# Float32 scores on four 64x64 quadrants of TensorE, and the probabilities turned before they are split

### Which function is being tuned?

```python
WS, HEADS, DH = 7, 4, 64
qk = einsum('bchw,oc->bohw', gn(x), qk_w)
v  = relu(einsum('bchw,oc->bohw', gn(x), v_w))
# per window of N = 49 tokens and per head, for both ways to cut windows
attn = softmax(einsum('bhnd,bhmd->bhnm', q, k) * DH ** -0.5, axis=-1)
o    = einsum('bhnm,bhmd->bhnd', attn, vv)
out  = x + o_remote + o_close
```

### What was edited?

- The scores of a window and a head become a float32 matmul of 64 rows by 64 columns. A window's two heads take two quadrants of TensorE's array, and windows with odd numbers take the other two; odd and even windows write to two PSUM banks.
- GpSimd's probabilities are turned in float32, by 64x64 matmuls, head by head, and alternate between two banks. Behind that, ScalarE copies the result to float16 (the high half) and VectorE subtracts (turned_low, the low half). p_hi on ScalarE and both p_lo on GpSimd are gone.
- Since the odd windows' heads lie exchanged, v_hi and v_lo are written exchanged too.
- VectorE's shift is in two instructions.
- The value projection has one bank, and waits for the v_lo of the step before.
- Lags are shortened, and settle, a weight load of the whole array, stands ahead of the scores and of the turn.
- The last normalization chunk moves from step 37 to 36.

```diff
@@ -53,15 +53,14 @@
 TILES = 2
 GROUP = NW * TOK
 STEPS = 32
-ZEROS = 14
+ZEROS = 12
 LAG_SCORES, LAG_MAX, LAG_SHIFT = 0, 0, 0
 LAG_EXP, LAG_SUM, LAG_DIVIDE = 1, 1, 2
-LAG_P = 3
 LAG_V = 3
-LAG_TURN, LAG_PT = 5, 5
-LAG_MIX, LAG_ADD = 6, 5
+LAG_TURN, LAG_PT, LAG_PTLOW = 4, 4, 4
+LAG_MIX, LAG_ADD = 5, 4
 LAG_Q, LAG_K = -2, -3
 FIRST = -3
 MOST = 6
...
@@ -107,7 +106,7 @@
         w_f = sb("w_f", [P, TILES, 768], F32)
         w_hi = sb("w_hi", [P, TILES, 768], F16)
         w_lo = sb("w_lo", [P, TILES, 768], F16)
-        select = sb("select", [P, TOK], F16)
+        select = sb("select", [P, TOK], F32)
         group_mean = sb("group_mean", [P, P], F32)
         smax = sb("smax", [P, 2, NW], F32)
...
@@ -115,9 +114,7 @@
         exps = sb("exps", [P, 2, GROUP], F32)
         sums = sb("sums", [P, 2, NW], F32)
         rsum = sb("rsum", [P, 2, NW], F32)
-        probs = sb("probs", [P, 2, GROUP], F32)
-        p_hi = sb("p_hi", [P, 2, NW, P], F16)
-        p_lo = sb("p_lo", [P, 2, NW, P], F16)
+        probs = sb("probs", [P, 2, GROUP + 16], F32)
         pt = sb("pt", [P, 2, 2, GROUP], F16)
         v_hi = sb("v_hi", [P, 2, NW, P], F16)
         v_lo = sb("v_lo", [P, 2, NW, P], F16)
...
@@ -139,10 +136,10 @@
         v_scale = inv_w[:, 1:2]
         half = sb("half", [P, TILES], F32)
-        ps_s = pb("ps_s", [P, 512])
+        ps_s = pb("ps_s", [P, 2, 512])
         ps_q = pb("ps_q", [P, 512])
         ps_k = pb("ps_k", [P, 512])
-        ps_v = [pb(f"ps_v{i}", [P, 512]) for i in range(2)]
+        ps_v = pb("ps_v", [P, 512])
         ps_t = pb("ps_t", [P, 2, 512])
         ps_o = pb("ps_o", [P, 512])
         ps_g = ps_k[:, 448:452]
...
@@ -235,6 +232,9 @@
         def by_window(a):
             return a.rearrange("p (w t) -> p w t", t=TOK)
+
+        def by_parity(a):
+            return a[:, :, 0:GROUP // 2].rearrange("p o (w t) -> p o w t", t=TOK)
         def by_row(a):
             return a.rearrange("p (w a b) -> p w a b", w=NW, b=WS)
...
@@ -250,7 +250,7 @@
-        FIRST_CHUNK, FIRST_K, LAST_CHUNK = 20, STEPS + LAG_K, 37
+        FIRST_CHUNK, FIRST_K, LAST_CHUNK = 20, STEPS + LAG_K, 36
         DOUBLE = 2 * (FIRST_K - FIRST_CHUNK)
         ORDER = [(FIRST_CHUNK + n // 2 if n < DOUBLE else
                   FIRST_K + (n - DOUBLE) * (LAST_CHUNK + 1 - FIRST_K) // (32 - DOUBLE),
...
@@ -319,6 +319,10 @@
                 mm(o, stat[0], mov[1], start=False, stop=False)
                 return mm(o, stat[1], mov[0], start=False, stop=last)
+            def settle():
+
+                nc.tensor.ldweights(w_hi[:, 0, 0:P], tile_position=(0, 0))
+
             def project(bank, dil, r, hp, col):
                 for c in range(TILES):
                     w = slice(col + P * hp, col + P * hp + P)
...
@@ -359,28 +363,35 @@
                 if not dil:
                     pe.wait_ge(s_kf, at.keys(g))
                 pe.wait_ge(s_shift, at.step(g - 1))
+                settle()
+                for j in range(NW // 2):
+                    for odd in range(2):
+                        w = 2 * j + odd
+                        for h in range(2):
+                            o, half = slice(64 * h, 64 * h + 64), 64 * (h ^ odd)
+                            f = mm(ps_s[half:half + 64, odd, j * TOK:j * TOK + TOK], q_f[o, g % 2, w, 64 * h:64 * h + 64],
+                                   tokens(k_f[o, hp, :], dil, r, w), start=True, stop=True)
+                f.then_inc(s_scores, 1)
+
+            def turn(at, g):
+                pe.wait_ge(s_norm, at.step(g))
+                pe.wait_ge(s_pt, at.step(g - 2))
+                settle()
                 for w in range(NW):
-                    f = mm(ps_s[:, w * TOK:w * TOK + TOK], q_f[:, g % 2, w, :], tokens(k_f[:, hp, :], dil, r, w),
-                           start=True, stop=True)
-                f.then_inc(s_scores, 1)
-
-            def turn(at, g):
-                pe.wait_ge(s_plo_b, at.step(g))
-                pe.wait_ge(s_pt, at.step(g - 1))
-                for k, part in enumerate((p_hi, p_lo)):
-                    for w in range(NW):
-                        f = mm(ps_t[:, k, w * TOK:w * TOK + TOK], part[:, g % 2, w, :], select[:],
-                               start=True, stop=True)
+                    for half in range(2):
+                        o = slice(64 * half, 64 * half + 64)
+                        f = mm(ps_t[o, g % 2, w * TOK:w * TOK + TOK], probs[o, g % 2, w * TOK:w * TOK + SLOT],
+                               select[o, :], start=True, stop=True)
                 f.then_inc(s_turn, 1)
             def values(at, g):
                 m, dil, r, hp = place(g)
-                pe.wait_ge(s_vlo, at.step(g - 2))
+                pe.wait_ge(s_vlo, at.step(g - 1))
                 cols = slice(512 + P * hp, 512 + P * hp + P)
                 for w in range(0, NW, 2):
                     for c in range(TILES):
                         at_w = slice((r * NW + w) * SLOT, (r * NW + w + 2) * SLOT)
-                        f = three(ps_v[g % 2][:, w * DH:w * DH + P], [a[:, dil, c, at_w] for a in (xn_hi, xn_lo)],
+                        f = three(ps_v[:, w * DH:w * DH + P], [a[:, dil, c, at_w] for a in (xn_hi, xn_lo)],
                                   (w_hi[:, c, cols], w_lo[:, c, cols]), c == 0, c == TILES - 1)
                 f.then_inc(s_v, 1)
...
@@ -451,21 +462,14 @@
                 act.wait_ge(s_xt, at.chunk(m, n))
                 copy(slotted(xn_hi[:, kind, t, :], r * NW * SLOT), by_window(xt[:, n % XT_BUFFERS, :])).then_inc(s_xhi, 1)
-            def p_part(at, g):
-
-                act.wait_ge(s_norm, at.step(g))
-                for h in range(2):
-                    o = slice(64 * h, 64 * h + 64)
-                    f = copy(slotted(p_hi[o, g % 2, 0, :], 64 * h, P), by_window(probs[o, g % 2, :]))
-                f.then_inc(s_phi, 1)
-
             def turned(at, g):
                 act.wait_ge(s_turn, at.step(g))
-                copy(pt[:, g % 2, :, :], ps_t[:, :, 0:GROUP]).then_inc(s_pt, 1)
+                copy(pt[:, g % 2, 0, :], ps_t[:, g % 2, 0:GROUP]).then_inc(s_pthi, 1)
             def exp(at, g):
                 act.wait_ge(s_shift, at.step(g))
+                act.wait_ge(s_norm, at.step(g - 2))
                 nc.scalar.activation(exps[:, g % 2, :], shifted[:, g % 2, :], ACT.Exp,
                                      scale=exp_scale[:, 0:1]).then_inc(s_exp, 1)
...
@@ -476,16 +480,15 @@
                 act.wait_ge(s_mix, at.step(g - 2))
                 for odd in range(2):
                     for h in range(2):
-                        src = ps_v[g % 2][64 * odd:64 * odd + 64, :].rearrange("p (j n) -> p j n", n=P)
-                        f = nc.scalar.activation(v_hi[64 * h:64 * h + 64, g % 2, odd::2, DH * h:DH * h + DH],
+                        half = 64 * (h ^ odd)
+                        src = ps_v[64 * odd:64 * odd + 64, :].rearrange("p (j n) -> p j n", n=P)
+                        f = nc.scalar.activation(v_hi[half:half + 64, g % 2, odd::2, DH * h:DH * h + DH],
                                                  src[:, :, DH * h:DH * h + DH], ACT.Relu)
                 f.then_inc(s_vhi, 1)
             def step(at, g, span=None):
                 if due(g - LAG_PT, span):
                     turned(at, g - LAG_PT)
-                if due(g - LAG_P, span):
-                    p_part(at, g - LAG_P)
                 if due(g - LAG_EXP, span):
                     exp(at, g - LAG_EXP)
                 if due(g - LAG_Q, span):
...
@@ -547,16 +550,22 @@
                 dve.wait_ge(s_var, at.image(m))
                 V.tensor_scalar(gstat[:, 1, :], ps_g[:, 2:4], GN_EPS, None, ALU.add).then_inc(s_gstat, 1)
+            def turned_low(at, g):
+                dve.wait_ge(s_pthi, at.step(g))
+                V.tensor_tensor(pt[:, g % 2, 1, :], ps_t[:, g % 2, 0:GROUP], pt[:, g % 2, 0, :],
+                                ALU.subtract).then_inc(s_pt, 1)
+
             def largest(at, g):
                 dve.wait_ge(s_scores, at.step(g))
-                V.tensor_reduce(smax[:, g % 2, :], by_window(ps_s[:, 0:GROUP]), axis=AX, op=ALU.max).then_inc(s_max, 1)
+                V.tensor_reduce(smax[:, g % 2, :].rearrange("p (j o) -> p o j", o=2), by_parity(ps_s), axis=AX, op=ALU.max).then_inc(s_max, 1)
             def shift(at, g):
                 dve.wait_ge(s_max, at.step(g))
-                V.tensor_tensor(by_window(shifted[:, g % 2, :]), by_window(ps_s[:, 0:GROUP]),
-                                smax[:, g % 2, :].unsqueeze(2).to_broadcast([P, NW, TOK]),
-                                ALU.subtract).then_inc(s_shift, 1)
+                for odd in range(2):
+                    f = V.tensor_tensor(by_window(shifted[:, g % 2, :])[:, odd::2, :], by_window(ps_s[:, odd, 0:GROUP // 2]),
+                                        smax[:, g % 2, odd::2].unsqueeze(2).to_broadcast([P, NW // 2, TOK]), ALU.subtract)
+                f.then_inc(s_shift, 1)
             def total(at, g):
                 dve.wait_ge(s_exp, at.step(g))
```

(63 more changed lines are left out.)

### What did one profiled run look like?

One profiled execution on the slowest core, in us unless ns is written; L12 is line 12 of the kernel. 1 busy time (PEld: TensorE's weight loads), 2 busy tenths in 40 slices (PEclk: granted clock), 3 DMA queues, 4 the chain that ended last, 5 costly groups with the idle time before them and its releaser, 6 DMA issues.

```text
span 6242.4 us, 222348 instructions
## 1 busy us (share of the span) xinstructions
PE 6125.2 (98%) x91594; PEld 5388.3 (86%) x91594; DVE 4969.5 (80%) x10995; ACT 5765.3 (92%) x11831; POOL 3654.6 (59%) x4206
## 2 busy tenths in 40 slices
PE   6999999999999999999999999999999999999999
PEld 5888888888888888888888888888888888888888
DVE  7888777887778877788877788777887778877787
ACT  6999999999999999999999999999999999999998
POOL 5655556655566555665555655556655566555565
PEclk9999999999999999999999999999999999999999
DMA  1101111001110011110111101111001111011110
GB/s 48 44 3 43 43 44 43 11 36 43 44 43 30 16 43 44 43 44 2 43 44 43 44 3 42 44 43 44 24 22 44 43 44 44 3 43 43 44 43 23
DMA packets 20684, 225.17 MB, mean 36 GB/s; under 512 B 2272, under 2 KB 2656, under 8 KB 2912
## 3 DMA queue, kind: packets, MB, share of 16 engines
q1 hardware_dynamic: 18720, 208.74, 8.4%
q10 hardware_dynamic: 832, 0.86, 0.0%
HBM read 106.84 MB, written 102.76 MB: 34 GB/s over the span
## 4 chain that ended last, share of the span: by engine, by line
PE 97%; issue 1%; ACT 1%; DMA 0%; DVE 0%; POOL 0%; ACTq 0%; POOLq 0%; DVEq 0%
PE ps_s L363 29%; PE ps_v L318 7%; PE ps_v L320 7%; PE ps_v L319 7%; PE ps_t L372 6%; PE ps_q L318 6%; PE ps_q L319 6%; PE ps_q L320 6%; PE ps_o L318 5%; PE ps_o L319 5%; PE ps_o L320 5%; PE ps_k L318 3%; PE ps_k L319 3%; PE ps_k L320 3%; DMA group_mean<-grp_dram 0%
## 5 line engine op out<-in xcount | busy, mean ns | idle before, releaser
L584 DVE SCALAR_TENSOR_TENSOR v_lo<-ps_v,v_hi 64x256 f16<-64x256 f32 x4108 | 1730.5, 421 | 497.6 <-ACT v_hi L480 453.6
L363 PE MATMUL ps_s<-k_f,q_f 128*128 128x49 f32 x16384 | 1996.3, 283 | 0.0
L363 PEld LDWEIGHTS ps_s<-k_f,q_f 128*128 128x128 f32 x16384 | 1910.1, 192 | 0.0
L480 ACT ACTIVATE v_hi<-ps_v 64x256 f16<-64x256 f32 x4108 | 1553.6, 378 | 154.3 <-PE ps_o L320 95.6
L695 POOL TENSOR_TENSOR xn_lo<-xt,xn_hi 128x392 f16<-128x392 f32 x1047 | 933.4, 913 | 1077.4 <-ACT xn_hi L434 1075.1
L711 POOL TENSOR_TENSOR p_lo<-probs,p_hi 64x392 f16<-64x392 f32 x1027 | 929.2, 905 | 1035.8 <-ACT p_hi L434 1022.9
L320 PE MATMUL ps_v<-w_hi,xn_lo 128*128 128x128 f16 x8216 | 1429.5, 219 | 4.8 <-issue 4.6
L319 PE MATMUL ps_v<-w_lo,xn_hi 128*128 128x128 f16 x8216 | 1428.6, 219 | 0.0
L318 PE MATMUL ps_v<-w_hi,xn_hi 128*128 128x128 f16 x8216 | 1427.7, 219 | 0.0
L434 ACT ACTIVATE q_f<-ps_q 64x392 f32<-64x392 f32 x2052 | 1018.2, 496 | 165.1 <-PE ps_q L320 143.9
L434 ACT ACTIVATE p_hi<-probs 64x392 f16<-64x392 f32 x2054 | 1094.2, 533 | 12.1
(11 more groups left out here) (67 smaller groups left out, 11494.5 us busy)
## 6 DMA issues: line engine op xcount, KB each, us to landing
img<-x_dram SPq DMA_DIRECT2D x66, 1568.0 KB, 8.9
out_dram<-img SPq DMA_DIRECT2D x64, 1568.0 KB, 6.1
w_f<-qk_wt_dram ACTq DMA_DIRECT2D x1, 512.0 KB, 11.8
w_f<-v_wt_dram ACTq DMA_DIRECT2D x1, 256.0 KB, 19.5
group_mean<-grp_dram ACTq DMA_DIRECT2D x1, 64.0 KB, 19.0
select<-sel_dram ACTq DMA_DIRECT2D x1, 12.2 KB, 15.1
```

Of the source, the lines that this page charges most:

```text
L363: f = mm(ps_s[:, w * TOK:w * TOK + TOK], q_f[:, g % 2, w, :], tokens(k_f[:, hp, :], dil, r, w), start=True, stop=True)
L480: f = nc.scalar.activation(v_hi[64 * h:64 * h + 64, g % 2, odd::2, DH * h:DH * h + DH], src[:, :, DH * h:DH * h + DH], ACT.Relu)
L584: f = V.scalar_tensor_tensor(v_lo[at_h], src[:, :, DH * h:DH * h + DH], 0.0, v_hi[at_h], ALU.max, ALU.subtract)
```

### How fast was the old version?

| what | before |
| --- | --- |
| time, median of 2 runs (us) | 6239.57 |
| time of the profiled execution (us) | 6244.16 |
| its span in the profile (us) | 6242.4 |
| TensorE matmuls busy (us, share) | 6125.2, 98% |
| VectorE busy | 4969.5, 80% |
| ScalarE busy | 5765.3, 92% |
| GpSimd busy | 3654.6, 59% |
| mean granted TensorE clock, share of full | 0.998 |
| share of TensorE in the chain of work that ended last | 97% |
| of it the scores (L363) | 29% |

### Did it help?

Change in run time: +47.1%.

The changed kernel takes 9178.77 us (median of 2 runs, 9176.66 to 9180.89) where the kernel before takes 6239.57: a ratio of 1.471, 95% interval 1.465 to 1.477. By 1,024 steps that is 8.96 us a step instead of 6.09.

The account below looks back on a forecast made before the run. A closed loop from values through v_lo back to values was to bound the step: 9.38 - 0.18 - 0.25 + 0.1 - 0.63 = 8.42 us, by 1,024 about 8,620 us, range 8,100 to 9,300.

Parts of the forecast that it names:

- The loop: Values wait for the v_lo of the step before, closing a round through TensorE, ScalarE and VectorE: 9.38 us before corrections.
- The scores, mis-sized: TensorE's scores as 32 quadrant passes: at least 0.8 us, 1.15 us with settle and drains, a gain of 0.63 us.
- The clock, named but not in the sum: TensorE in its new gaps: a lower clock would add more time; no size given.
- The sum: Whole step: 9.38 - 0.18 - 0.25 + 0.1 - 0.63 = 8.42 us, by 1,024 about 8,620 us.
- the other terms: Round of 9.38 us, less 0.18 for v_hi's wait, less about 0.25 for k_f, plus some 0.1 for the handover.
- The low case: TensorE's scores on quadrants at half of the estimated time: 8,050 us for the kernel.
- The dearer turn: TensorE's turn of the probabilities: its extra cost falls into TensorE's new idle time; no size given.
- The other side: v_lo is done in time through a misread order; VectorE bounds the time near 5,750 us; chance of faster 0.04.

### Why was the prediction right?

The main cause is the bank that the value projection lost to the scores. With two banks for the values and one for the turned probabilities, and all the rest of the change in place, the kernel took 6089.37 us instead of 9178.77; the kernel before, with only the values cut to one bank, took 11349.09 instead of 6239.99. The change is thus two things of opposite sign, and their sizes depend on each other: in the kernel before the lost bank costs 5,109 us, with the rest of the change in place 3,089; the rest takes 151 us off while the values have two banks, and 2,170 us (11349.09 to 9178.77) once they have one.

- **The loop.** I predicted that values (TensorE's value projection) would wait for the v_lo of the step before (VectorE's low half of the same values), and that values, scores, project_q, q_f, k_f, v_hi and v_lo would follow one another with no overlap between rounds. The trace shows just this order, with 0.05 us between the end of v_lo and the next values, and a round of 8.09 us at full clock. That the round could be read from the kernel before is due to its fixed order: all parts were there, in that order, and only the start of values was free.
- **The scores, mis-sized.** I took 1.15 us for the 32 passes of a step on the quadrants (a float32 matmul is two passes), a gain of 0.63 us: 0.8 us from passes that start 25 ns apart, and 0.35 us for settle (the weight load ahead of them) and drains. The passes took 0.61 us where the windows are of neighbouring pixels and 0.87 us where they are dilated, about 0.74 on average, and settle with the change of shape some 0.09: 0.83 us, a gain of 0.95. Most of the error is thus in settle and drains. The 25 ns, read on the whole array, were no floor either: 0.61 us is 19 ns a pass, though 0.87 is 27.
- **The clock, named but not in the sum.** I wrote that a lower clock in the new gaps would add more, and put nothing in for it. The mean granted clock fell to 0.883. With the gap filled by work that nobody reads it was 0.999, and the time 8345.20 us: the clock costs at least about 834 us, or 0.81 us a step.
- **The sum.** 8.42 us a step was forecast, 8.96 measured. With the gap filled, at full clock, the step was 8.15, 0.27 below the forecast: the scores account for 0.32, and the other terms together were 0.05 too low. The clock brought 0.81 on top. That the total lay in the range is in part luck, since the two errors partly cancel: with the scores at my 1.15 us and the clock as measured, the step would have been 8.42 + 0.81 = 9.23 us and the kernel some 9,450 us, above my 9,300 (an estimate). The low case that I gave for quadrants twice as fast, 8,050 us, comes to 8,033 by my own sum and lay under my range.
- **The dearer turn.** I placed it in TensorE's idle time. The float32 turn takes 1.07 us instead of 0.41, and behind it TensorE still waits 2.19 us for v_lo on average, so no cost of it shows here. Where the values have two banks TensorE is 98% busy, and then it eats most of what the scores gain: the passes' gain of 1.04 less 0.66 is 0.38 us, and some 0.09 us each for settle and the change of shape ahead of scores and turn leaves 0.20; measured were 151 us by 1,024 = 0.15.
- **The other side.** The strongest way to a faster kernel, that I had misread an order, that v_lo was in time and VectorE set the bound near 5,750 us, did not happen. With two banks kept for the values the bound was not VectorE (87% busy) either, but TensorE again (98%), at 6,089 us.

The Trainium skill, "PSUM — Partial Sum Buffer", specifications, gives the accumulator eight banks a partition; both kernels' lists of tiles add up to eight. A second bank for the scores had to be taken from someone, and the page "TensorEngine Tiling (Array Packing)", restrictions and gotchas, names this pressure: "Different row tiles write to different PSUM banks". Which stage can spare one the runs tell: the turn could, the values could not.

### What carries over to other kernels?

When a change takes a buffer from a stage, list who waits for that buffer's last reader and walk from there through each engine's fixed order; if you come back to the start, add up the whole round, because it bounds the step whatever the busy shares say. In this kernel the second buffer belonged to the stage whose reader is last in its engine's order (v_lo is last on VectorE), and could come from one whose readers are early (the copy behind the turn is first on ScalarE, its low half ahead of the maximum on VectorE); no other kernel was tried. Add the clock to any sum that opens gaps on TensorE, as a term and not as a remark.

### What did the runs show of the hardware that was not expected?

- **Work in a gap made the kernel faster.** TensorE's mean granted clock went from 0.883 to 0.999 with 1.65 us of extra matmuls in a gap of about 2.2 us, and 834 us came off. In the changed kernel the clock moved between its two levels, 2.4 and 1.2 GHz: in a slow round of 9.60 us (from 4414.81) it fell 0.6 us after the wait and stayed low through values, scores and the start of project_q. The Trainium skill, "TensorE: Matmul & The Clock Gate", part 1, says that the engine's recent activity sets the clock; the filled gap agrees.
- **Four quadrants and two.** 32 float32 passes of 64x64 with 49 columns took 0.61 us in the scores, which use all four quadrants, and 1.07 us in the turn, which uses the two on the diagonal. The Trainium skill, "TensorEngine Tiling (Array Packing)", key properties, says that tiles load weights and multiply in parallel; the shorter scores agree. No run changes the number of quadrants alone, so the cause of the turn's longer time stays open.
- **The step of the moving operand.** The same 32 passes of the scores took 0.61 us where the keys lie next to each other and 0.87 us (4486.67 to 4487.54 in the changed kernel, at full clock) where they lie 8 elements apart. In the kernel before, on the whole array, it was 1.78 us for both (for the dilated windows 3102.66 to 3104.44). That the stride is the cause is argued from which steps are slow, not isolated by a run.
